# Output bias on the residual rows by an accumulating transfer from GpSimd, in place of two row products a group

## Chip, cores and metric

One core of one Trainium2 chip. The metric is the device time of one execution in microseconds (us); the times shown are three runs of the kernel before and one profiled execution of it.

## What is computed

8192 tokens (16 x 512) of 128 floats. Both branches read the same normalised rows, and both are added to the input:

```
xn = layernorm(x)
q, k, v = xn @ w + b                  16 heads of 8, window of 7 tokens
attn = softmax(q . k_window * scale) over the window
ffn  = top-2 of 8 experts: sum gate * 2 * gelu(xn @ W1[e].T) @ W2[e].T
out  = x + (attn(v_window) @ w_o + b_o) + ffn
```

`b_o`, a row of 128 numbers that is the same for every token, is the output bias that this change moves.

## The kernel before, in words

Each of the 128 partitions holds 64 consecutive tokens, and the program goes through them in 8 groups of 8 tokens a partition (`GROUPS`, `GROUP`), each in two halves of 4. The order on each engine is written out by hand; engines meet through semaphores. `X` holds all input rows (64 x 128 floats a partition) from the start, and the results are added into it in place and stored from it.

For group n: ScalarE normalises the rows (`normalise`, L502), PE transposes them (`transposes`, L1019), ScalarE and VectorE (DVE) split them into a high and a low part, PE projects them to v, k, q and the gate logits (`project`, L1051) and computes the experts' hidden values (`hidden`, L1117), ScalarE applies gelu into `hid` (L572). DVE picks the two best experts of each token (`choose`, L805), GpSimd makes the two gates (`weigh`, L421), PE turns them (`gates_T`, L1140) and ScalarE copies them out (`gates_in`). SyncE writes them to DRAM and broadcasts them from there into `spread_gates` by four transfers of 512 KB, two for each half (`spread_out`, L324 to L340). GpSimd multiplies `hid` by them (`gated`, L446, four operations a half). PE multiplies the result by `W2` into the bank `ybank` (`experts_out`, L1103). DVE does the attention: `products` (L847), a sum, softmax, `weighted` (L908); PE transposes and sums its result (`attention_out`, L1150) and adds the projection to the same bank (`project_out`, L1172). ScalarE copies the bank to `y_sb` and GpSimd adds it to `X` (`result`, L415); SyncE stores the group (`store`, L342). For the last group DVE adds straight from the bank (`last_result`, L920).

The main loop's body t works on several groups at once: attention and experts' output of group t, hidden values of t + 1, projection of t + 2, normalisation of t + 3. GpSimd's body t is, in this order: `gated(t, 0)`, `weigh(t + 1)`, `gated(t, 1)` (for t = 1 `weigh` comes first), `result` of group t - 1 and `scale_group(t + 4)`. SyncE's queue is in order too: `store(n - 2)` stands ahead of `spread_out(n)`, so a store that waits for its results holds back the gates' transfers behind it.

The bias before: `bias_r` is a tile of zeros but for row 0, which holds the rounded bias repeated 4 times, and row 32, which holds what the rounding left. GpSimd makes both at the start (L475 to L478) from two small transfers (L311). A product with a tile of ones then puts the bias into all 128 rows of the bank, ahead of the experts' 16 products:

```
nc.tensor.matmul(ybank[h][:], ones_r[:], bias_r[:], start=True, stop=False, skip_group_check=True)
```

Of the kernel before, what the change touches and what calls it, by code (L numbers as in the profile page):

```python
# [13 lines left out]
P = 128  # L14
# [78 lines left out]
def attention_and_experts(nc, x, w_proj, b_proj, w1, wo, bo, w2, const, out):  # L93
# [6 lines left out]
    with ExitStack() as ctx:  # L100
        def sb(name, shape, dt=f32):
            return ctx.enter_context(nc.sbuf_tensor(name, shape, dt))
# [17 lines left out]
        w2_sb = sb("w2_sb", [P, CHUNKS, DIM])  # L120
        bias_r = sb("bias_r", [P, HD], f32r)
        ones_r = sb("ones_r", [P, P], f32r)

# [32 lines left out]
        gates = sb("gates", [P, P])  # L156
        gT = sb("gT", [GW, P])
        gates_dram = nc.dram_tensor("gates_dram", (EXPERTS, GROUP * P), f32, kind="Internal").ap()

# [17 lines left out]
        last_one = early(0, 1, P)  # L177
        bias_raw = early(0, 64, HD)
        bias_hi = early(1, 64, HD).bitcast(f32r)
        halo_xn = early(1, P, HALO, DIM)  # L180
# [48 lines left out]
        s_w1_lo = sem("s_w1_lo")  # L229
        s_bias_hi = sem("s_bias_hi")  # L230
        s_bias_r = sem("s_bias_r")
        s_stat0 = sem("s_stat0")
# [41 lines left out]
        s_y = sem("s_y")  # L274
        s_y_sb = sem("s_y_sb")
        s_res = sem("s_res")
        s_last = sem("s_last")
# [19 lines left out]
        def _(sp):  # L297
# [9 lines left out]
            for a, b in ((0, P - 16), (P - 16, P - 1)):  # L307
                src = x_tok[(a + 1) * PER:(b + 1) * PER, :].rearrange("(p j) h -> p j h", j=PER)
                sp.dma_start(XH[a:b, REACH:HALO, :], src[:, 0:REACH, :]).then_inc(s_halo, 16)
            for row in (0, 32):  # L310
                sp.dma_start(bias_raw[row:row + 1, :], bass.AP(bo.tensor, 0, [[0, 1], [0, HALF], [1, DIM]]))\  # L311
                    .then_inc(s_bias, 16)
            for n in range(1, GROUPS):
# [46 lines left out]
        def _(pool):  # L360
# [50 lines left out]
            def scale_group(n):  # L411
                scale_and_shift(group_rows, GROUP, s_rstd, NORM_STEPS * (n - EARLY), (s_stat, n - EARLY + 1), s_norm,
                                used=(s_xn, n))

            def result(t, h):  # L415
                pool.wait_ge(s_y_sb, 2 * t + h + 1)
                xs = X[:, bass.ds(t * GROUP + h * HALF, HALF), :]
                nc.gpsimd.tensor_tensor(xs, xs, y_sb[h][:].rearrange("p (j n) -> p j n", j=HALF),  # L418
                                        ALU.add).then_inc(s_res, 1)
# [36 lines left out]
            def body(t):  # L456
                pool.wait_ge(s_top, TOP_STEPS * min(t + 2, GROUPS))
                if t == 1:
                    weigh(t + 1)
                gated(t, 0)  # L460
                if t > 1 and active(t + 1):
                    weigh(t + 1)
                gated(t, 1)
                for h in range(2):
                    result(t - 1, h)
                if active(t + 4):
                    scale_group(t + 4)
# [3 lines left out]
            inverse_root(2, halo_rows, 0, HALO)  # L471
            pool.wait_ge(s_pow, 3)
            pool.wait_ge(s_bias, 16 * 2)
            pool.wait_ge(s_zero, 3)
            nc.gpsimd.tensor_copy(bias_r[0:1, :], bias_raw[0:1, :]).then_inc(s_bias_r, 1)  # L475
            nc.gpsimd.tensor_copy(bias_hi[32:33, :], bias_raw[32:33, :]).then_inc(s_bias_hi, 1)
            pool.wait_ge(s_bias_hi, 1)
            nc.gpsimd.tensor_tensor(bias_r[32:33, :], bias_raw[32:33, :], bias_hi[32:33, :].bitcast(f32),  # L478
                                    ALU.subtract).then_inc(s_bias_r, 1)
            pool.wait_ge(s_bias_r, 2)  # L480
            inverse_root(3, group_rows, 0, GROUP)
# [6 lines left out]
            weigh(1)  # L488
            inverse_root(6, group_rows, 0, GROUP)
            for t in range(1, GROUPS):  # L490
                body(t)
# [209 lines left out]
        def _(dve):  # L701
            nc.vector.memset(bias_r[:].bitcast(f32), 0.0).then_inc(s_zero, 1)
            nc.vector.memset(gates[:], 0.0).then_inc(s_zero, 1)
            nc.vector.memset(ones_r[:].bitcast(f32), 1.0).then_inc(s_zero, 1)
            nc.vector.memset(xn[:, :, FREE:DIM], 1.0).then_inc(s_one, 1)
# [214 lines left out]
            def last_result(h):  # L920

                t = GROUPS - 1
                dve.wait_ge(s_y, 2 * t + h + 1)
                xs = X[:, t * GROUP + h * HALF:t * GROUP + (h + 1) * HALF, :]
                nc.vector.tensor_tensor(xs, xs, ybank[h][:].rearrange("p (j n) -> p j n", j=HALF),
                                        ALU.add).then_inc(s_last, 1)
# [64 lines left out]
            choose(0)  # L991
            dve.wait_ge(s_bias_r, 2)
            products(0, 0)
# [24 lines left out]
        def _(pe):  # L1018
# [84 lines left out]
            def experts_out(t, h):  # L1103

                pe.wait_ge(s_hidg, 2 * CHUNKS * t + (h + 1) * CHUNKS)
                if past(t, 1):
                    pe.wait_ge(s_y_sb, 2 * t + h - 1)
                nc.tensor.matmul(ybank[h][:], ones_r[:], bias_r[:], start=True, stop=False, skip_group_check=True)
                for j in range(HALF):
                    for m in range(CHUNKS):  # L1110
                        last = nc.tensor.matmul(ybank[h][:, j * DIM:(j + 1) * DIM],  # L1111
                                                hid[:, h * CHUNKS + m, j * P:(j + 1) * P],
                                                w2_sb[:, m, :],
                                                start=False, stop=False, skip_group_check=True)
                last.then_inc(s_w2, 1)
# [119 lines left out]
            pe.wait_ge(s_w2_scaled, 1)  # L1235
            pe.wait_ge(s_bias_r, 2)
            project(2, 0)
# [52 lines left out]
```

## Time and profile before

| What | Value |
|---|---|
| Median of 3 runs | 275.15 us (274.77 to 275.65) |
| The profiled execution's own time | 275.66 us |
| Its span, first to last instruction | 273.8 us |
| Granted clock of PE, mean of the span | 0.994 of full |
| Busy: PE, DVE, ScalarE, GpSimd | 92%, 94%, 61%, 53% |
| DMA, mean over the span | 99 GB/s, 27.12 MB |

The profile gives, for each engine, its busy time and, ahead of each operation, how long the engine was idle and what released it. A wait for several semaphores is put down to the one that the profile saw last. The chain is the work that ended last, followed backwards. The DMA share is the mean busy share of the core's 16 transfer engines. In rows, POOL is GpSimd, ACT is ScalarE, SPq is SyncE's queue, PEld is PE's weight load. A number after x counts operations.

### The profile page before, as it was taken

To read this page: it belongs to the slowest core of one execution; us is meant where nothing else is said; L and a number is where in the kernel's file an instruction comes from. 1 tells how busy PE (TensorE), PEld (TensorE's weight loads), DVE (VectorE), ACT (ScalarE), POOL (GpSimd) and SP (SyncE) were. 2 spreads that over 40 slices of the span, in tenths; PEclk is the share of its full clock that TensorE was granted. 3 is DMA by queue.
4 is the path that set the end of the run, shared out by engine and by line. 5 is a ranking of instruction groups with operands and counts; after the bars stand their busy time and mean duration, and the time that the engine had idled before them with its cause. 6 is when DMAs were issued, how large, how long until landed. Compare 5 with 4: busy or idle time off the path is not lost.

```text
span 273.8 us, 5107 instructions
## 1 busy us (share of the span) xinstructions
PE 252.4 (92%) x1826; PEld 233.0 (85%) x1826; DVE 257.3 (94%) x513; ACT 167.3 (61%) x441; POOL 144.8 (53%) x174
## 2 busy tenths in 40 slices
PE   3988976999999999999999999999999999799595
PEld 3576866888999899988998899988998999699585
DVE  4979989999999999999999999999999999999992
ACT  1499985785469565867568756867554644453100
POOL 2634227921896289459935777037912594079000
PEclk9999999999999999999999999999999999999979
DMA  7644297003902850295027601490039202860102
GB/s 230 200 151 153 88 161 147 2 0 91 212 13 84 192 117 0 85 195 111 2 83 185 123 0 56 103 218 16 1 124 211 54 4 81 170 140 2 77 0 77
DMA packets 13399, 27.12 MB, mean 99 GB/s; under 512 B 1079, under 2 KB 2750, under 8 KB 13374
## 3 DMA queue, kind: packets, MB, share of 16 engines
q1 hardware_dynamic: 12940, 26.15, 39.4%
q10 hardware_dynamic: 434, 0.65, 0.7%
q8 instruction: 14, 0.23, 0.4%
q14 instruction: 11, 0.09, 0.1%
HBM read 22.34 MB, written 4.46 MB: 98 GB/s over the span
## 4 chain that ended last, share of the span: by engine, by line
PE 68%; DMA 15%; DVE 12%; POOL 2%; issue 1%; SPq 1%; ACT 0%; POOLq 0%; ACTq 0%; DVEq 0%
PE chain L1167 19%; PE ybank L1111 16%; PE front L1135 10%; DMA X<-in_x_dram 10%; PE front L1048 6%; PE chain L1092 5%; PE ybank L1175 4%; DMA spread_gates<-gates_dram 3%; PE chain L1135 3%; DVE prod L847 3%; DVE qbank L854 3%; PE front L1033 2%; PE chain L1048 2%; POOL hid L453 2%; DVE prod L908 2%; DMA gates_dram<-gT 2%
## 5 line engine op out<-in xcount | busy, mean ns | idle before, releaser
L453 POOL TENSOR_TENSOR hid<-hid,spread_gates 128x512 f32<-128x512 f32 x64 | 80.1, 1283 | 48.6 <-DMA spread_gates<-gates_dram 27.1
L847 DVE TENSOR_TENSOR prod<-qbank,KV 128x3584 f32<-128x3584 f32 x16 | 62.2, 3889 | 1.9 <-PE chain L1167 1.6
L908 DVE TENSOR_TENSOR prod<-qbank,KV 128x3584 f32<-128x3584 f32 (+1 forms) x22 | 62.3, 2864 | 0.0
L1111 PEld LDWEIGHTS ybank<-w_sb,hid 128*128 128x128 f32 x512 | 59.7, 192 | 0.7
L1111 PE MATMUL ybank<-w_sb,hid 128*128 128x128 f32 x512 | 59.7, 275 | 0.0
L1167 PE MATMUL chain<-const_sb,prod 128*128 128x128 f32 x448 | 53.4, 278 | 5.7 <-DVE prod L908 4.9
L1167 PEld LDWEIGHTS chain<-const_sb,prod 128*128 128x128 f32 x448 | 51.0, 144 | 8.0 <-DVE prod L908 4.0
L572 ACT ACTIVATE hid<-front 128x512 f32<-128x512 f32 x48 | 27.5, 594 | 8.2 <-PE front L1135 6.1
L854 DVE TENSOR_REDUCE qbank<-prod 128x448 f32<-128x3584 f32 x8 | 31.2, 3894 | 0.2
L601 ACT ACTIVATE oT_sb<-chain 128x512 f32<-128x512 f32 x16 | 9.6, 598 | 28.0 <-PE chain L1167 28.0
L1092 PE MATMUL chain<-const_sb,prod 128*128 128x128 f32 x192 | 22.7, 275 | 0.0
L1092 PEld LDWEIGHTS chain<-const_sb,prod 128*128 128x128 f32 x192 | 22.2, 192 | 0.1
L595 ACT ACTIVATE qbank<-qbank 128x448 f32<-128x448 f32 x16 | 8.4, 528 | 21.6 <-DVE qbank L890 21.2
L1135 PE MATMUL front<-x_hi,w_lo 128*128 128x512 f32 x48 | 20.6, 430 | 0.7 <-ACT hid L572 0.5
L408 POOL TENSOR_TENSOR group_rstd<-group_rstd,const_sb 128x8 f32<-128x8 f32 (+1 forms) x6 | 8.6, 1432 | 21.8 <-DVE group_rstd L735 21.8
L1048 PE MATMUL front<-wp_lo,x_hi 128*128 128x392 f32 x48 | 17.1, 356 | 3.0 <-DVE x_lo L795 1.7
L556 ACT ACTIVATE KV<-front 128x256 f32<-128x256 f32 x48 | 18.7, 389 | 1.4 <-PE front L1048 1.4
L511 ACT ACTIVATE xn<-X,group_shift,group_rstd 128x127 f32<-128x127 f32 x48 | 19.1, 513 | 0.0
L1135 PE MATMUL front<-x_lo,w_hi 128*128 128x512 f32 x48 | 19.1, 397 | 0.0
L1135 PE MATMUL front<-x_hi,w_hi 128*128 128x512 f32 x48 | 18.9, 394 | 0.0
L418 POOL TENSOR_TENSOR X<-X,oT_sb 128x512 f32<-128x512 f32 x14 | 17.7, 1282 | 0.0
L1175 PE MATMUL ybank<-w_out,oT_sb 128*128 128x128 f32 x128 | 16.8, 275 | 0.0
(146 smaller groups left out, 485.0 us busy)
## 6 DMA issues: line engine op xcount, KB each, us to landing
spread_gates<-gates_dram SPq DMA_DIRECT2D x32, 512.0 KB, 9.2
X<-in_x_dram SPq DMA_DIRECT2D x7, 512.0 KB, 3.5
out_dram<-X SPq DMA_DIRECT2D x7, 512.0 KB, 2.7
X<-in_x_dram SPq DMA_DIRECT2D x2, 256.0 KB, 4.1
out_dram<-X SPq DMA_DIRECT2D x2, 256.0 KB, 2.0
prod<-in_x_dram SPq DMA_DIRECT2D x2, 168.0 KB, 4.8
prod<-in_w_dram ACTq DMA_DIRECT2D x1, 256.0 KB, 5.6
w_sb<-in_w_dram SPq DMA_DIRECT2D x1, 256.0 KB, 3.8
```

The costliest lines, as they stand in the source:

```text
L453: nc.gpsimd.tensor_tensor(hid[:, i, :], hid[:, i, :], spread_gates[:, m, h * HD:(h + 1) * HD], ALU.mult).then_inc(s_hidg, 1)
L511: last = act.activation(xn[:, j, 0:FREE], X[:, bass.ds(n * GROUP + j, 1), 0:FREE], ACT.Identity, bias=shift[:, j:j + 1], scale=rstd[:, j:j ...
L572: act.activation(hid[:, i, :], rounds[i % 3][:], ACT.Gelu).then_inc(s_hid, 1)
L847: nc.vector.tensor_tensor(prod[h][:], spread(qbank[h][:, 0:1], [0, WINDOW], [1, HD]), windows(K0, slot), ALU.mult).then_inc(s_qk, 1)
L854: nc.vector.tensor_reduce(qbank[1][:, 0:HALF * WH], spread(prod[1][:, 0, 0:1], [HEAD_DIM, HALF * WH], [1, HEAD_DIM]), AX, ALU.add).then_in ...
L908: last = nc.vector.tensor_tensor(spread(prod[h][:, 0, first * DIM:first * DIM + 1], [HD, WINDOW], [HEAD_DIM, pairs], [1, HEAD_DIM]), sprea ...
L1048: last = nc.tensor.matmul(bank[:, 0:width], a, b[:, 0:width], start=i == 0, stop=i == 2)
L1092: last = nc.tensor.matmul(chain[0][:, c * P:(c + 1) * P], p, ident, is_transpose=True, start=d == 0, stop=d == HEAD_DIM - 1)
L1111: last = nc.tensor.matmul(ybank[h][:, j * DIM:(j + 1) * DIM], hid[:, h * CHUNKS + m, j * P:(j + 1) * P], w2_sb[:, m, :], start=False, stop ...
L1135: last = nc.tensor.matmul(rounds[i % 3][:], a[:, m * P:(m + 1) * P], c[:, h * HALF:(h + 1) * HALF, :], start=a is w1_lo, stop=a is w1_hi a ...
L1167: last = nc.tensor.matmul(chain[h][:, j * P:(j + 1) * P], prod[h][:, k, j * DIM:(j + 1) * DIM], ident, is_transpose=True, start=k == 0, st ...
L1175: last = nc.tensor.matmul(ybank[h][:, j * DIM:(j + 1) * DIM], oT_sb[h][:, j * P:(j + 1) * P], w_out[:], start=False, stop=True, skip_group ...
```

## The change

The bank no longer gets the bias. At the start one transfer writes `b_o` eight times into a DRAM tensor `bias_dram` of 8 x 128 floats. For each group n an accumulating transfer, issued from GpSimd, reads these 4 KB for every partition and adds them to the 8 rows of the group in `X` (`add_bias`). It waits until the group's rows are loaded and normalised. The residual add of a group (`result`, `last_result`) waits for the group's transfer. Groups 0 to 2 are issued one after the other before GpSimd's body 1; group t + 2 is issued in body t, between `result` and `scale_group`. The tiles, the semaphores and the waits of the bias before are gone, and the experts' first product of a half now starts the bank.

```diff
@@ sync
-            for row in (0, 32):
-                sp.dma_start(bias_raw[row:row + 1, :], bass.AP(bo.tensor, 0, [[0, 1], [0, HALF], [1, DIM]]))\
-                    .then_inc(s_bias, 16)
+            sp.dma_start(bias_dram, bass.AP(bo.tensor, 0, [[0, GROUP], [1, DIM]])).then_inc(s_bias, 16)
@@ gpsimd
+            def add_bias(n):
+
+                pool.wait_ge(s_xn, n + 1)
+                if n == 0:
+                    for h in range(2):
+                        pool.wait_ge(s_x0[h], 16)
+                else:
+                    pool.wait_ge(s_x, 16 * n)
+                if n == 0:
+                    pool.wait_ge(s_bias, 16)
+                nc.gpsimd.dma_start(X[:, n * GROUP:(n + 1) * GROUP, :].rearrange("p j n -> p (j n)"),
+                                    bass.AP(bias_dram.tensor, 0, [[0, P], [1, GROUP * DIM]]), accum_op=ALU.add)\
+                    .then_inc(s_biased[n], 16)
+
             def result(t, h):
+                if h == 0:
+                    pool.wait_ge(s_biased[t], 16)
...
                 for h in range(2):
                     result(t - 1, h)
+                if active(t + 2):
+                    add_bias(t + 2)
                 if active(t + 4):
                     scale_group(t + 4)
...
-            pool.wait_ge(s_pow, 3)
-            pool.wait_ge(s_bias, 16 * 2)
-            pool.wait_ge(s_zero, 3)
-            nc.gpsimd.tensor_copy(bias_r[0:1, :], bias_raw[0:1, :]).then_inc(s_bias_r, 1)
-            nc.gpsimd.tensor_copy(bias_hi[32:33, :], bias_raw[32:33, :]).then_inc(s_bias_hi, 1)
-            pool.wait_ge(s_bias_hi, 1)
-            nc.gpsimd.tensor_tensor(bias_r[32:33, :], bias_raw[32:33, :], bias_hi[32:33, :].bitcast(f32),
-                                    ALU.subtract).then_inc(s_bias_r, 1)
-            pool.wait_ge(s_bias_r, 2)
...
+            for n in range(3):
+                add_bias(n)
             for t in range(1, GROUPS):
                 body(t)
@@ vector
-            nc.vector.memset(bias_r[:].bitcast(f32), 0.0).then_inc(s_zero, 1)
-            nc.vector.memset(ones_r[:].bitcast(f32), 1.0).then_inc(s_zero, 1)
...
@@ tensor
-                nc.tensor.matmul(ybank[h][:], ones_r[:], bias_r[:], start=True, stop=False, skip_group_check=True)
                 for j in range(HALF):
                     for m in range(CHUNKS):
...
-                                                start=False, stop=False, skip_group_check=True)
+                                                start=j == 0 and m == 0, stop=False, skip_group_check=True)
```

GpSimd's order at the start of the main loop, before. The first row is the last `inverse_root`, then come `weigh(2)`, the eight products of `gated(1, 0)` and `gated(1, 1)`, `result` of group 0 and the first step of `scale_group(5)`:

```order
L408 TENSOR_TENSOR group_rstd<-group_rstd,const_sb 128x8
L427 TENSOR_TENSOR g_first<-g_exp,const_sb 128x8
L427 TENSOR_TENSOR g_first<-g_first,const_sb 128x8
L427 TENSOR_TENSOR g_second<-g_exp,g_first 128x8
L427 TENSOR_TENSOR g_sel<-g_sel,g_first 128x64
L427 TENSOR_TENSOR g_sel<-g_sel,g_second 128x64
L442 TENSOR_TENSOR gates<-g_sel 128x8x8
L453 TENSOR_TENSOR hid<-hid,spread_gates 128x512 x8
L418 TENSOR_TENSOR X<-X,oT_sb 128x512 x2
L371 TENSOR_TENSOR group_mean<-group_st 128x8
```

The same place with the change (line numbers are those of the changed kernel):

```order
L402 TENSOR_TENSOR group_rstd<-group_rstd,const_sb 128x8
L419 DMA X<-bias_dram 128x1024 x3
L437 TENSOR_TENSOR g_first<-g_exp,const_sb 128x8
L437 TENSOR_TENSOR g_first<-g_first,const_sb 128x8
L437 TENSOR_TENSOR g_second<-g_exp,g_first 128x8
L437 TENSOR_TENSOR g_sel<-g_sel,g_first 128x64
L437 TENSOR_TENSOR g_sel<-g_sel,g_second 128x64
L452 TENSOR_TENSOR gates<-g_sel 128x8x8
L463 TENSOR_TENSOR hid<-hid,spread_gates 128x512 x8
L428 TENSOR_TENSOR X<-X,oT_sb 128x512 x2
L419 DMA X<-bias_dram 128x1024
L365 TENSOR_TENSOR group_mean<-group_st 128x8
```

Three transfers now stand ahead of `weigh(2)`, and one between `result` and `scale_group`; each later body has one there too, up to body 5.

On PE, the output of the experts of group 0 and the first hidden values of group 1, before:

```order
L1048 MATMUL front<-wp_hi,x_hi 128x392
L1108 MATMUL ybank<-bias_r,ones_r 128x512
L1111 MATMUL ybank<-w_sb,hid 128x128 x16
L1135 MATMUL front<-x_hi,w_lo 128x512
L1135 MATMUL front<-x_lo,w_hi 128x512
```

and with the change:

```order
L1052 MATMUL front<-wp_hi,x_hi 128x392
L1114 MATMUL ybank<-w_sb,hid 128x128 x16
L1138 MATMUL front<-x_hi,w_lo 128x512
L1138 MATMUL front<-x_lo,w_hi 128x512
```

One product of 512 columns is gone ahead of the experts' products, here and at the 15 other halves.

## Rows read from the trace of the kernel before

**Rows 1.** The page: busy time of each engine, and the chain that ended last.

```profile
PE 252.4 (92%) x1826; PEld 233.0 (85%) x1826; DVE 257.3 (94%) x513; ACT 167.3 (61%) x441; POOL 144.8 (53%) x174
...
PE 68%; DMA 15%; DVE 12%; POOL 2%; issue 1%; SPq 1%; ACT 0%; POOLq 0%; ACTq 0%; DVEq 0%
```

**Rows 2.** Busy time by stretch: PE, PEld, DVE, ACT, POOL, granted clock, DMA share, GB/s.

```profile
109.55:139.51 29.96, 29.81 (x224) 28.02 (x223) 29.74 (x54) 20.80 (x55) 21.71 (x30) 1.00 0.40 90
```

**Rows 3.** Timeline of DVE: start, length, operation, idle before it and its releaser.

```profile
65.21 3.89 DVE L847 TENSOR_TENSOR prod<-qbank,KV 128x3584 f32<-128x3584 f32 x1 [0.68 <-PE chain L1167]
...
130.34 3.89 DVE L847 TENSOR_TENSOR prod<-qbank,KV 128x3584 f32<-128x3584 f32 x1
...
188.93 1.29 DVE L795 TENSOR_TENSOR x_lo<-front,x_hi 128x512 fp32r<-128x512 f32 x2 [0.63 <-ACT x_hi L528]
...
218.82 3.89 DVE L847 TENSOR_TENSOR prod<-qbank,KV 128x3584 f32<-128x3584 f32 x1 [0.56 <-PE chain L1167]
```

**Rows 4.** Timeline of GpSimd (POOL), from the end of the start to body 3.

```profile
60.81 1.65 POOL L408 TENSOR_TENSOR group_rstd<-group_rstd,const_sb 128x8 f32<-128x8 f32 x1 [4.54 <-DVE group_rstd L735]
68.67 0.20 POOL L427 TENSOR_TENSOR g_first<-g_exp,const_sb 128x8 f32<-128x8 f32 x1 [6.21 <-ACT g_exp L607]
...
77.37 5.00 POOL L453 TENSOR_TENSOR hid<-hid,spread_gates 128x512 f32<-128x512 f32 x4 [0.24 <-DMA spread_gates<-gates_dram]
82.32 2.52 POOL L418 TENSOR_TENSOR X<-X,oT_sb 128x512 f32<-128x512 f32 x2
...
96.55 5.00 POOL L453 TENSOR_TENSOR hid<-hid,spread_gates 128x512 f32<-128x512 f32 x4 [6.00 <-ACT hid L572]
...
104.53 0.33 POOL L442 TENSOR_TENSOR gates<-g_sel 128x64 f32<-128x64 f32 x1
...
123.66 2.54 POOL L453 TENSOR_TENSOR hid<-hid,spread_gates 128x512 f32<-128x512 f32 x2 [3.13 <-ACT hid L572]
```

**Rows 5.** SyncE's queue, issues of the broadcast; below, the page's row on them.

```profile
63.67 3.24 SPq L339 DMA_DIRECT2D spread_gates<-gates_dram  x4
...
87.84 3.18 SPq L339 DMA_DIRECT2D spread_gates<-gates_dram  x4
...
spread_gates<-gates_dram SPq DMA_DIRECT2D x32, 512.0 KB, 9.2
```

**Rows 6.** The chain in order of time, around bodies 1 and 2: start, length, what.

```profile
79.56 0.23 PE ybank L1108
...
83.36 0.24 PE ybank L1108
...
105.10 0.14 PE chain L1148
```

**Rows 7.** Busy time by stretch, columns as in rows 2, around the broadcasts and a store.

```profile
63.60:68.00 4.40, 4.06 (x35) 3.66 (x34) 3.72 (x2) 2.66 (x4) 0.00 (x0) 1.00 0.44 101
...
68.00:72.00 4.00, 4.00 (x39) 4.00 (x38) 4.00 (x5) 2.68 (x6) 2.94 (x6) 1.00 1.01 234
85.50:87.30 1.80, 1.80 (x17) 1.75 (x17) 1.80 (x1) 1.78 (x4) 0.74 (x4) 1.00 0.82 309
87.30:92.00 4.70, 4.70 (x26) 3.86 (x25) 4.56 (x29) 2.50 (x5) 2.81 (x7) 1.00 0.33 91
```

**Rows 8.** The chain in order of time, group 0's experts.

```profile
48.08 0.50 PE ybank L1108
...
55.15 0.23 PE ybank L1108
```

**Rows 9.** Timeline of DVE and of GpSimd at the start.

```profile
4.44 0.87 DVE L748 BATCH_NORM_STATS2 group_st<-X 128x6 f32<-128x128 f32 x4 [2.60 <-DMA X<-in_x_dram]
...
16.05 1.64 POOL L408 TENSOR_TENSOR group_rstd<-group_rstd,const_sb 128x8 f32<-128x8 f32 x1 [1.59 <-DVE group_rstd L735]
```

**Rows 10.** PE behind its longest late gap, and the granted clock after it.

```profile
260.56 1.65 PE L1167 MATMUL chain<-const_sb,prod 128*128 128x128 f32 x11 [3.51 <-DVE prod L908]
...
262.00:266.00 4.00, 4.00 (x23) 3.90 (x22) 4.00 (x5) 0.22 (x1) 0.00 (x0) 0.57 0.00 0
```

More of the change, by code:

```diff
@@ L120, in attention_and_experts @@
         w2_sb = sb("w2_sb", [P, CHUNKS, DIM])
-        bias_r = sb("bias_r", [P, HD], f32r)
-        ones_r = sb("ones_r", [P, P], f32r)
         def row_buffers(name, count):
@@ L157, in attention_and_experts @@
         gT = sb("gT", [GW, P])
+        bias_dram = nc.dram_tensor("bias_dram", (GROUP, DIM), f32, kind="Internal").ap()
         gates_dram = nc.dram_tensor("gates_dram", (EXPERTS, GROUP * P), f32, kind="Internal").ap()
@@ L177, in attention_and_experts @@
         last_one = early(0, 1, P)
-        bias_raw = early(0, 64, HD)
-        bias_hi = early(1, 64, HD).bitcast(f32r)
         halo_xn = early(1, P, HALO, DIM)
@@ L229, in attention_and_experts @@
         s_w1_lo = sem("s_w1_lo")
-        s_bias_hi = sem("s_bias_hi")
-        s_bias_r = sem("s_bias_r")
         s_stat0 = sem("s_stat0")
@@ L275, in attention_and_experts @@
         s_y_sb = sem("s_y_sb")
+        s_biased = [sem(f"s_biased{n}") for n in range(GROUPS)]
         s_res = sem("s_res")
@@ L922, in last_result @@
                 t = GROUPS - 1
+                if h == 0:
+                    dve.wait_ge(s_biased[t], 16)
                 dve.wait_ge(s_y, 2 * t + h + 1)
@@ L991, in _ @@
             choose(0)
-            dve.wait_ge(s_bias_r, 2)
             products(0, 0)
@@ L1235, in _ @@
             pe.wait_ge(s_w2_scaled, 1)
-            pe.wait_ge(s_bias_r, 2)
             project(2, 0)
```

## The prediction

> **What bounds the kernel now.** I first read the busy shares and the chain that ended last [rows 1]. TensorE (PE) and VectorE (DVE) are both above 90% busy, and the chain lies on PE for 68%. That looks as if every PE instruction removed were time gained. So I next read one pass of the main loop, which I call body t after the program's t [rows 2]: from 109.55 to 139.51, 29.96 us, PE is busy 29.81 and DVE 29.74. Neither has slack, so the chain could as well have been drawn along DVE. Then I read where DVE waits in the middle of the program, since DVE also starts the last operation: 0.68 us at 65.21 for PE, 0.63 at 188.93 for ScalarE's copy of what PE transposed, 0.56 at 218.82 for PE [rows 3]. These are all that a lighter PE can give back; the waits near the end follow transposes that stay.
>
> The third view is GpSimd's timeline [rows 4]. GpSimd has idle time, but a loop runs through it: the residual add ends at 84.84 (82.32 + 2.52), which releases the store and, behind it on SyncE's queue, the write of the gates and their broadcast at 87.84 [rows 5]; its first half lands before 96.55, where the product with the gates starts. The view names ScalarE there, but 87.84 plus the broadcast's 9.2 us to landing [rows 5] fits: GpSimd waits there for the broadcast. Then come the new gates, ready at 104.86 (104.53 + 0.33), which PE takes at 105.10 [rows 6]. That is a slack of 0.24 us. One turn, 96.55 to 123.66, takes 27.1 us, less than the 29.96 of a body, so later bodies have more room. Last I read how full the transfer engines are [rows 7].
>
> **The change, part by part.** *Removed on PE*: 16 products, two a group. In the chain each costs 0.23 us [rows 6], 0.46 a body. The first stands there with 0.50 [rows 8], but the next product would pay for the start instead, so I count 0.23. The pair of group 0 lies between GpSimd's release at 48.08 and DVE's wait at 65.21: DVE gains 0.46 of its 0.68. Each pair after it takes another 0.46 us from PE's body; by 188.93 four pairs have, so the waits of 0.63 and 0.56 are gone. Everything else that PE sheds, DVE's own work hides. With nothing added, the gain is 0.46 + 0.63 + 0.56 = 1.65 us.
>
> *Removed at the start*: two fills on DVE; it then waits 2.60 us for the first rows anyway [rows 9]: nothing. Two casts and a subtraction on GpSimd; behind them it waits 1.59 us for DVE, up to 16.05 [rows 9]: nothing. One small transfer less on SyncE, whose next load waits for the rows of group 0: nothing.
>
> *Added on GpSimd*: eight issues. The trace has no transfer issued from GpSimd. The nearest row is SyncE's, four issues of the broadcast in 3.24 us [rows 5], 0.8 each; I take a third more, 1.1 us. Below, zero. Above: three issues follow each other at 62.46 (60.81 + 1.65), where GpSimd then idles 6.21 us [rows 4]. So nothing is lost up to 2.1 us an issue. In the next body the issue falls in idle time of 6.00 us [rows 4]. I count nothing.
>
> *Added on the transfer engines*: eight accumulating transfers of 512 KB. No row has one. Prices in time of all 16 engines: a plain transfer of that size, the store, fills 0.82 of 1.80 us, 309 GB/s being 556 KB with the gates in it; scaled to 524 KB, 1.4 us. The broadcast reads at 234 GB/s at a share of 1.01, 2.3 us per 524 KB [rows 7]. An accumulating transfer reads the bias and the rows and writes one of them. Its price is at least a plain 1.4; reading twice at the plain pace is 2.8; a broadcast read plus a plain one is 3.7. I take 2.8, as the bias is read in 4 KB pieces like the stores and not in the broadcast's 2 KB. The Trainium skill (Collectives: The Full Stack, "The bandwidth ceiling: the fold count and why AG ≠ RS ≠ AR") says that a reduce costs more not for its add but because it reads two sources; by that the price is twice a copy's, and no run here has shown it yet. The skill's DMA: Bandwidth & Descriptors ("Anatomy of one DMA — SWDGE (gpsimd) path") puts the variable part of a transfer issued from GpSimd at bytes over 436 GB/s, an estimate of 1.2 us here; by that the sum would be the one of rival two.
>
> *Where they collide*. The first three are issued from 62.5 on, and SyncE's broadcast for body 1 at 63.67 [rows 5]. From 63.6, when the first can have been issued (62.46 + 1.1), to 68 the engines have 4.4 x (1 - 0.44) = 2.5 us of room, and from 68 to 72 none [rows 7]. So the second half of the broadcast lands 3 x 2.8 - 2.5 = 5.9 us later. GpSimd, which already waits 0.24 us for it at 77.37 [rows 4], starts its four products at 83.3 and ends at 88.3. PE needs them at 83.36 less 0.69 [rows 6] and waits 5.6 us. The next loop starts that late, and there the fourth accumulate meets the gates' small write and the broadcast. From 87.3 to 92 the share is 0.33 [rows 7], so there is room for 3.1 us, 3.4 with what the store leaves before, and that suffices, but the small write can stand behind up to 2.8 us of accumulate. I take 1.0, with ends 0 and 2.8. Call x the sum, by which the gates at 104.86 are late: 6.9 us.
>
> PE takes them x - 0.24 later than before. Two bias products fewer follow, so PE is x - 0.70 late at 130.3, and DVE, which in the row at 130.34 [rows 3] starts right behind PE's transposes, is as late. Later the waits of 0.63 and 0.56 go. The change in all is **x - 1.89**, so x = 1.9 us decides the sign. With 6.9 it is +5.0 us. Afterwards the loop takes 27.1 + 1.0, under a body's 29.96, and costs nothing more. PE's clock: after a gap of 3.51 us the granted clock was 0.57 of full in the mean from 262 to 266 [rows 10], so mostly the lower level of 1.2 GHz, which loses 1.7 us; the forecast wait of 5.6 us may do the same. PE's own work from 83.36 to 105.10 is 21.7 us, the loop's (82.37 to 104.86) is 22.5 + 1.0, so those 1.7 us nearly fit. I count zero.
>
> The sum is made against the profiled execution, 275.66 us (273.8 of span); the median of the runs is 275.15, 0.5 lower. 275.66 + 5.0 = 280.7, less 0.5: **280.2 us**.
>
> **The rivals.** *One, faster*: the accumulates do not push the broadcast, because the engines overlap two queues or serve the broadcast first; then x is under 0.24 and the time 275.15 - 1.65 = 273.5. For it: no row shows two loaded queues, so a share of 1.01 may hide waiting that another queue can fill. Against: at that share the broadcast moves 234 GB/s, and the store 309, so a third more at most is to be had. Chance 0.28.
>
> *Two, no change*: an accumulate costs what a plain transfer does, 1.4 us. Then x = 3 x 1.4 - 2.5 = 1.7 and the change -0.2: 275.0. It is decided by one read instead of two. Chance 0.14. The Trainium skill's bytes over 436 GB/s (the section named above) lands beside this rival: with an estimate of 1.2 us, x is 1.1 and the change -0.8 us.
>
> *Three, dearer*: an accumulate costs twice my price, 5.6 us. Then the broadcast is 14.3 late, the fourth finds 3.4 us of room for 5.6 and adds 2.2 + 1.0, so x = 17.5, the loop becomes 30.3 us, longer than a body, for three bodies: 15.6 + 1.0 = 16.6 us, 291.8. Chance 0.10.
>
> *Four, slower by the issue*: GpSimd's issues are held up behind DVE. If each of the three waited out one of DVE's products of 3.9 us [rows 3], GpSimd would reach the gates' first step at 74.2 instead of 68.67, 5.5 us late, end its second four products at 87.6 instead of 82.37 and give x = 5.2, +3.3 us: 278.5. It decides from (6.2 + 0.24 + 1.9) / 3 = 2.8 us an issue on. Against it: DVE's long operations read one tile from PSUM and one from SBUF [rows 3]. Chance 0.06. The Trainium skill's SBUF — State Buffer ("SBUF: two separate sides") says that while DVE runs an operation in a two-port mode, GpSimd cannot write the descriptors of its transfer; that is this rival as a rule, and no row here shows such a wait.
>
> *The forecast*, a price between 2.0 and 4.5 us with x between 3.6 and 13: 0.42.
>
> **How the numbers follow.** A measurement of this kernel can tell about 0.3%, 0.8 us. Forecast, three and four are slower: 0.58. Two is the same: 0.14. One is faster: 0.28. The forecast's own bounds: 2.3 us (the broadcast's pace for the whole) gives x = 5.4 and 278.7; 3.7 us gives 8.6, the fourth adds up to 2.0, x = 10.6, +8.7, 283.9. The range takes in rival one below, 273.5 less the 0.3 by which a median may miss, and a price just above 3.7, 285: 273.2 to 285.0; what is left out is most of rival three.
>
> **What would show it.** In the changed profile: no bias product before the experts' products; three GpSimd transfers near 62.5, an accumulate of 4 KB a piece lasting about twice the store's pieces; the broadcast of body 1 landing near 83 instead of 77; a PE wait of about 5 us before the second half of experts' products in body 1 for GpSimd; the 29.96 us of later bodies kept; DVE's waits at 188.93 and 218.82 gone. If that PE wait is absent and DVE's first wait shrinks to 0.2, rival one holds. If GpSimd shows gaps of over 3 us at its issues while the transfer engines are idle, it is rival four. If every body grows, the accumulate is dearer than I think.

## The result, and the profile after

Six executions of the changed kernel have a median of 286.02 us (285.38 to 288.07), six of the kernel before 275.02 (274.77 to 275.69): ratio 1.040, interval 1.037 to 1.043. **The change is 11.0 us slower**; 5.0 were forecast, and 286.0 lies above the range. The profiled execution has a span of 284.2 us against 273.8, granted clock 0.982. Here and below, medians are over all executions of a kernel; the ratios are over its fast ones, which leaves out one execution (e_again's of 283.69), so a ratio need not be the quotient of two medians.

The page of the changed kernel, to be held against [rows 1]: busy shares, one queue, the chain by engine and by line, and three rows on transfers (count, KB each, median us from issue to landing).

```profile
PE 252.4 (89%) x1810; PEld 232.7 (82%) x1810; DVE 257.3 (91%) x511; ACT 167.9 (59%) x441; POOL 148.8 (52%) x179
...
q0 software_dynamic: 1152, 4.19, 8.0%
...
DMA 32%; POOL 26%; PE 14%; DVE 12%; ACT 8%; issue 4%; SPq 2%; POOLq 0%; ACTq 0%; DVEq 0%
DMA spread_gates<-gates_dram 21%; POOL hid L463 17%; DMA gates_dram<-gT 10%; PE chain L1170 5%; POOL X L428 4%; POOL g_first L437 3%; DVE qbank L857 3%; PE ybank L1114 3%; PE front L1138 2%; SPq L333 2%; DVE prod L850 1%; DMA X<-in_x_dram 1%; ACT hid L577 1%; PE chain L1138 1%; ACT KV L561 1%
...
spread_gates<-gates_dram SPq DMA_DIRECT2D x32, 512.0 KB, 9.4
X<-bias_dram POOLq DMA_DIRECT2D x8, 512.0 KB, 6.4
...
gates_dram<-gT SPq DMA_DIRECT2D x8, 32.0 KB, 5.1
```

PE was 68% of the chain and is 14%; the transfers have 32% and GpSimd 26%. The kernel changed its bound: from PE and DVE, both full, to the loop of GpSimd and SyncE. The queue q0 holds the eight accumulates: 8.0% of 284.2 us is 22.7, so each takes **2.84 us of all 16 engines** (forecast 2.8). The last row is the one to look at, and this is the same row on the page before:

```profile
gates_dram<-gT SPq DMA_DIRECT2D x8, 32.0 KB, 2.5
```

The gates' small write takes twice as long to land, though its bytes are the same. Where that stands is seen in the chain of the changed kernel, in order of time (start, length, what):

```profile
62.49 0.57 SPq L333
...
64.43 18.80 DMA spread_gates<-gates_dram
...
83.36 0.45 POOL hid L463
...
88.31 2.46 POOL X L428 x2
...
90.78 0.37 SPq L338
...
91.26 5.49 DMA gates_dram<-gT
...
96.77 0.59 SPq L333
...
97.41 7.52 DMA spread_gates<-gates_dram
...
105.08 5.01 POOL hid L463 x4
```

First link: the broadcast for body 1, pushed by the three accumulates, releases GpSimd at 83.36 (77.37 in [rows 4]). Second link: from the gates' write at 91.26 to the broadcast at 96.77 are 5.5 us. GpSimd's timeline shows what collided with it:

```profile
62.85 2.88 POOL L419 DMA_DIRECT2D X<-bias_dram  x3
...
74.69 5.02 POOL L463 TENSOR_TENSOR hid<-hid,spread_gates 128x512 f32<-128x512 f32 x4 [3.85 <-DMA spread_gates<-gates_dram]
83.36 4.95 POOL L463 TENSOR_TENSOR hid<-hid,spread_gates 128x512 f32<-128x512 f32 x4 [3.65 <-DMA spread_gates<-gates_dram]
...
90.70 0.88 POOL L419 DMA_DIRECT2D X<-bias_dram  x1
...
105.08 5.01 POOL L463 TENSOR_TENSOR hid<-hid,spread_gates 128x512 f32<-128x512 f32 x4 [9.36 <-DMA spread_gates<-gates_dram]
...
135.17 5.01 POOL L463 TENSOR_TENSOR hid<-hid,spread_gates 128x512 f32<-128x512 f32 x4 [7.06 <-DMA spread_gates<-gates_dram]
...
165.62 5.01 POOL L463 TENSOR_TENSOR hid<-hid,spread_gates 128x512 f32<-128x512 f32 x4 [7.02 <-DMA spread_gates<-gates_dram]
```

The accumulate is issued at 90.70, the store and the gates' write 0.1 and 0.6 us behind it: all wait for the same residual adds. One turn is 30.1 us (105.08 to 135.17), then 30.45; it was 27.1 [rows 4]. PE's timeline, waits of body 1 and the gates:

```profile
79.77 3.84 PE L1114 MATMUL ybank<-w_sb,hid 128*128 128x128 f32 x32 [1.42 <-POOL hid L463]
88.36 6.38 PE L1114 MATMUL ybank<-w_sb,hid 128*128 128x128 f32 x32 [4.75 <-POOL hid L463]
...
113.45 0.33 PE L1151 MATMUL chain<-const_sb,gates 128*128 128x128 f32 x1 [0.80 <-POOL gates L452]
```

The second 32 products take 6.38 us where 32 took 3.84 just before. The stretches, columns as in [rows 2], say why:

```profile
88.36:92.00 3.64, 3.64 (x17) 3.64 (x18) 3.54 (x29) 0.00 (x0) 3.64 (x6) 0.50 0.13 46
92.00:96.00 4.00, 4.00 (x24) 3.73 (x24) 2.86 (x1) 0.53 (x1) 3.17 (x9) 0.79 0.97 220
...
143.55:173.97 30.42, 29.53 (x220) 27.61 (x220) 30.16 (x54) 20.92 (x55) 19.71 (x29) 1.00 0.48 106
```

Behind the wait of 4.75 us the granted clock was 0.50, the level of 1.2 GHz. The last row is a later body: PE's 29.53 us now stand in 30.42, as long as the loop's turn. DVE, against [rows 3]:

```profile
102.03 3.89 DVE L850 TENSOR_TENSOR prod<-qbank,KV 128x3584 f32<-128x3584 f32 x1 [7.17 <-PE chain L1170]
...
138.40 3.89 DVE L850 TENSOR_TENSOR prod<-qbank,KV 128x3584 f32<-128x3584 f32 x1
...
197.60 1.29 DVE L798 TENSOR_TENSOR x_lo<-front,x_hi 128x512 fp32r<-128x512 f32 x2 [0.63 <-ACT x_hi L533]
...
228.02 3.89 DVE L850 TENSOR_TENSOR prod<-qbank,KV 128x3584 f32<-128x3584 f32 x1 [0.57 <-PE chain L1170]
```

DVE is 8.1 us late at its product at 138.40 (130.34 before), 9.2 at 228.02 (218.82), and the span is 10.4 longer. The 0.63 us that should have gone are still there.

### The profile page after: what moved, and what is told of

The parts are those of the page before. It is cut to its first block, busy times and chain, and to the rows that moved or that the text cites. A ratio compares the mean times of both kernels' runs of the same rounds, so it can differ in the third digit from the quotient of the medians.

```text
span 284.2 us, 5091 instructions
## 1 busy us (share of the span) xinstructions
PE 252.4 (89%) x1810; PEld 232.7 (82%) x1810; DVE 257.3 (91%) x511; ACT 167.9 (59%) x441; POOL 148.8 (52%) x179
## 4 chain that ended last, share of the span: by engine, by line
DMA 32%; POOL 26%; PE 14%; DVE 12%; ACT 8%; issue 4%; SPq 2%; POOLq 0%; ACTq 0%; DVEq 0%
DMA spread_gates<-gates_dram 21%; POOL hid L463 17%; DMA gates_dram<-gT 10%; PE chain L1170 5%; POOL X L428 4%; POOL g_first L437 3%; DVE qbank L857 3%; PE ybank L1114 3%; PE front L1138 2%; SPq L333 2%; DVE prod L850 1%; DMA X<-in_x_dram 1%; ACT hid L577 1%; PE chain L1138 1%; ACT KV L561 1%
## 5 line engine op out<-in xcount | busy, mean ns | idle before, releaser
L1114 PE MATMUL ybank<-w_sb,hid 128*128 128x128 f32 x512 | 62.1, 283 | 7.3 <-POOL hid L463 7.3
L1114 PEld LDWEIGHTS ybank<-w_sb,hid 128*128 128x128 f32 x512 | 61.0, 199 | 8.4 <-POOL hid L463 8.2
L857 DVE TENSOR_REDUCE qbank<-prod 128x448 f32<-128x3584 f32 x8 | 31.1, 3894 | 0.2
L1096 PE MATMUL chain<-const_sb,prod 128*128 128x128 f32 x192 | 22.7, 275 | 0.0
```

What stands on the lines that cost most here:

```text
L857: nc.vector.tensor_reduce(qbank[1][:, 0:HALF * WH], spread(prod[1][:, 0, 0:1], [HEAD_DIM, HALF * WH], [1, HEAD_DIM]), AX, ALU.add).then_in ...
L1096: last = nc.tensor.matmul(chain[0][:, c * P:(c + 1) * P], p, ident, is_transpose=True, start=d == 0, stop=d == HEAD_DIM - 1)
```

## The experiments

Sixteen runs, each on the same chip as runs of the kernel before, ratios against those. The last column is the median over a run's eight writes. In the expectations, the kernel "with all moved" is c_all_moved, and the one with "the early burst" is e_bodies_moved.

| Run | Median us | Ratio (interval) | Gates' write to landing, us |
|---|---|---|---|
| the change | 286.02 | 1.040 (1.037 to 1.043) | 5.1 |
| a_no_bias | 274.54 | 0.998 (0.996 to 1.000) | 2.5 |
| b_one_row | 278.96 | 1.010 (1.005 to 1.015) | 4.2 |
| f_plain_copy | 285.39 | 1.034 (1.028 to 1.041) | 4.9 |
| c_all_moved | 273.77 | 0.993 (0.990 to 0.996) | 2.5 |
| d_start_moved | 279.69 | 1.014 (1.010 to 1.018) | 5.2 |
| e_bodies_moved | 282.34 | 1.021 (1.015 to 1.027) | 2.5 |
| g_behind_gates | 294.03 | 1.064 (1.060 to 1.069) | 2.5 |
| c_again | 274.28 | 0.993 (0.989 to 0.996) | 2.5 |
| i_filled_wait | 283.08 | 1.025 (1.020 to 1.031) | 2.5 |
| j_write_first | 282.13 | 1.025 (1.018 to 1.032) | 1.8 |
| k_burst_two | 279.38 | 1.012 (1.006 to 1.018) | 2.5 |
| l_moved_write_first | 274.20 | 0.992 (0.989 to 0.996) | 2.1 |
| m_filled_short | 279.16 | 1.014 (1.010 to 1.017) | 2.5 |
| e_again | 279.57 | 1.017 (1.011 to 1.023) | 2.5 |
| n_change_filled | 287.40 | 1.042 (1.037 to 1.047) | 5.2 |
| change_again | 285.51 | 1.036 (1.033 to 1.039) | 5.2 |

**a_no_bias**: only the removal. The output has no bias at all.

```diff
-                if active(t + 2):
-                    add_bias(t + 2)
...
-            for n in range(3):
-                add_bias(n)
```

> Leaves the output bias out altogether: neither the products nor the accumulating transfers are there. Theory (collision: the transfers of GpSimd's queue take turns with SyncE's, hold back the broadcast of body 1 and in every body the small write of the gates, so that the loop residual add - gates' write - broadcast - product with gates takes 30.4 us instead of 27.1): all of the loss is the transfers', so this kernel shows only the gain of the 16 products, forecast 1.65 us: 273.4. Rival (something in the removal itself, the experts' first product starting the bank or PE running ahead): still slower than before, up to 286.

1.1 us gained at the median, with an interval of 0 to 1.2 us; the forecast 1.65 lies a little outside it. The removal gains at most that and loses nothing, so the loss of the change is what it added.

**b_one_row**: each accumulate takes in one of the group's eight rows, 512 bytes a partition; the other seven get no bias.

```diff
-                nc.gpsimd.dma_start(X[:, n * GROUP:(n + 1) * GROUP, :].rearrange("p j n -> p (j n)"),
-                                    bass.AP(bias_dram.tensor, 0, [[0, P], [1, GROUP * DIM]]), accum_op=ALU.add)\
+                nc.gpsimd.dma_start(X[:, n * GROUP, :],
+                                    bass.AP(bias_dram.tensor, 0, [[0, P], [1, DIM]]), accum_op=ALU.add)\
```

> The eight accumulating transfers stay at their places, but each adds the bias to one of the group's eight rows only (512 B a partition instead of 4 KB; seven of eight rows get no bias). Theory: an eighth of the bytes, pieces far shorter than 0.33 us, so the gates' write and the broadcast are held back by under 0.5 us: 273.4 to 274.6, turns of the loop 27.1 to 27.6. Rival (GpSimd's issue, 0.87 us each, its latency to the first piece, or the residual add waiting for the transfer): the number of issues and waits is the same, so 285 to 286.

A miss: 278.96 against 273.4 to 274.6. An eighth of the bytes still costs 1% (4.4 us more than a), and the gates' write takes 4.2 us instead of 2.5. In the records of the transfers, the 128 short pieces (0.066 us each in the mean, so 0.53 us of the 16 engines) stretch the gates' 64 pieces over 1.9 us (90.03 to 91.92); before they lie within 0.35 us (87.04 to 87.40). The engines' time doesn't explain that.

**f_plain_copy**: the same transfers without the add, so that the rows of `X` are overwritten and the input is missing from the output.

```diff
-                                    bass.AP(bias_dram.tensor, 0, [[0, P], [1, GROUP * DIM]]), accum_op=ALU.add)\
+                                    bass.AP(bias_dram.tensor, 0, [[0, P], [1, GROUP * DIM]]))\
```

> As the change, but the transfers overwrite the rows with the bias instead of adding to them (the input is left out of the output). Theory: a piece costs about 0.16 us instead of 0.33, the same places: the broadcast of body 1 is held back about half as long (3 us), the gates' write by 1.5, turns of the loop 28.6, under a body's 29.96: 276 to 278. Rival (the time depends on a second queue being there and not on its pieces' length): 285 to 286.

A miss. A plain 4 KB piece takes 0.159 us (median) where an accumulating one takes 0.327, and yet the kernel is nearly as slow and the gates' write as late (4.9). Rival two, in which a plain price gives no change, would have failed even with its price right.

**c_all_moved**: the same eight accumulates, each issued where the transfer engines are idle.

```diff
             gated(0, 0)
+            add_bias(0)
             gated(0, 1)
+            add_bias(1)
             weigh(1)
...
-            for n in range(3):
-                add_bias(n)
...
                 if t > 1 and active(t + 1):
                     weigh(t + 1)
+                if t > 1:
+                    add_bias(t)
                 gated(t, 1)
...
-                if active(t + 2):
-                    add_bias(t + 2)
```

> The full accumulating transfers, issued where the transfer engines are idle: group 0 between the two halves of GpSimd's products of body 0, group 1 behind them, groups 2 to 7 in body t between the gates' making (weigh) and the second half of the products. Theory: no collision with broadcast, store or gates' write; GpSimd's turn grows by 0.87 to 28.0 us, under a body: 273.4 to 274.2, faster than both kernels. Rival (issue time or the residual add's wait is what costs): 280 or more, with turns above 29.96.

Faster than either kernel. It ran again beside the next three:

> The kernel with all accumulates moved into idle stretches of the transfer engines, run once more beside the three others. Theory: 273.8, 0.993 of the kernel before. If the first run was chance: 275, 0.997 to 1.0.

0.993 both times. SyncE's queue in c_again:

```profile
85.12 0.37 SPq L338 DMA_DIRECT2D out_dram<-X  x1
85.59 0.47 SPq L324 DMA_DIRECT2D gates_dram<-gT  x1
88.14 3.32 SPq L333 DMA_DIRECT2D spread_gates<-gates_dram  x4
```

From write to broadcast 2.55 us, with all accumulates in the program. So neither their number nor their bytes lose the time by themselves; it is their places.

**d_start_moved** and **e_bodies_moved**, one place each. d has the start of c, and in the loop one accumulate where the change has it (`add_bias(t + 1)` behind `result`); e has the change's burst of three ahead of body 1, and later ones one a body behind `weigh`.

```diff
d  -                if active(t + 2):
d  -                    add_bias(t + 2)
d  +                if active(t + 1):
d  +                    add_bias(t + 1)
...
e  +                if t > 1 and active(t + 1):
e  +                    add_bias(t + 1)
e                   gated(t, 1)
```

> Groups 0 and 1 get their bias before body 1, between the products with the gates, when the transfer engines are idle; groups 2 to 7 get it one a body in the place where the change puts it, behind the two residual adds. Theory (two separate losses: a burst that pushes the broadcast of body 1, and 3.0 us in each later turn because the accumulate meets the gates' small write): no push, so the second loop starts near 96.1, but each of its turns with an accumulate takes 30.4 us, and the last 27.1. Five turns of 30.4 instead of a mean of 29.0 in the kernel with all moved: 7 us over that kernel's 273.8, so 281. Rival (the long turns are a consequence of body 1's push, and an accumulate alone in that place costs nothing): turns of 29.0 and 274.

> The three accumulates before body 1 stay as in the change; the later ones go one a body behind the gates' computation, when the transfer engines are idle. Theory: body 1 is pushed as in the change (GpSimd's second four products end at 88.3, PE waits 4.8 us for them), the gates' write and its broadcast are 2.5 us apart again, the loop starts near 102, and its turns of 27 us fit under PE's body: 273.8 + 5.2 = 279. Rival (the push alone explains the change, since PE never gets rid of it): 285 to 286.

SyncE's queue in d_start_moved:

```profile
83.16 0.37 SPq L338 DMA_DIRECT2D out_dram<-X  x1
83.63 0.47 SPq L324 DMA_DIRECT2D gates_dram<-gT  x1
89.12 3.31 SPq L333 DMA_DIRECT2D spread_gates<-gates_dram  x4
```

5.5 us again, from body 1 on and without any burst: the loop's loss stands alone. Chips differ, so the losses are better added as ratios, each less c_again's 0.993: the loop costs 0.021, the burst 0.028 (0.024 in e_again, below), and both together, in the change, 0.047 (0.043 in change_again). Within the intervals of the table, the two add up. d came out 1.3 under my number, e 3.3 over it; PE's clock is the subject of i and m for that reason.

**g_behind_gates**: the change, with GpSimd waiting for the gates' write before it issues.

```diff
                 if active(t + 2):
+                    pool.wait_ge(s_gates_out, 16 * (t + 2))
                     add_bias(t + 2)
```

> As the change, but GpSimd waits until the gates' small write has landed before it issues the accumulates of groups 3 to 7. Theory one (the transfer engines' time is what counts, whichever transfer it falls on): gates' write and broadcast 2.5 us apart again, but the broadcast lands up to 2.8 us later; the turn stays at 30 us or more and the time at 284 to 286. Theory two (only the small write suffers, because its landing is waited for before four issues): the broadcast is not delayed, turns are 27.5 and the time is 279 to 280.

Worse than both theories. Its chain, to be held against that of the change:

```profile
91.06 2.48 DMA gates_dram<-gT
...
93.55 0.59 SPq L333
...
94.19 11.47 DMA spread_gates<-gates_dram
```

The write is free again (2.48), but the first half of the broadcast takes 11.47 in place of 7.52: 3.0 us won, 4.0 lost, and the turns are 31.1 to 32.4 us. Theory two is gone: beside the broadcast the accumulate costs more, not less. So the small write is where the change loses its time, but it is not the only transfer that an accumulate there would hold.

**j_write_first** and **l_moved_write_first**: the same edit on the change and on c_all_moved.

```diff
             for n in range(GROUPS):
+                spread_out(n)
                 if n >= 2:
                     store(n - 2)
-                spread_out(n)
```

> The change with one edit on SyncE: the gates' small write and their broadcast are queued ahead of the store of the group before instead of behind it. The write then leaves before the residual adds end, so before the accumulate of that body is issued. Theory: the write lands 2.3 us after its issue, the turn of GpSimd's loop falls under PE's body, and only body 1's push is left: 282, as with the later accumulates moved. Rival (an accumulate holds whatever goes on beside it, now the broadcast's pieces): turns of 30 and 285 to 286.

> All accumulates in idle stretches, and the gates' write and broadcast ahead of the store on SyncE. Theory: PE and DVE set the time there and not GpSimd's loop, so nothing changes beyond 0.3%: 274.0, 0.993. If the loop still costs something, 272 to 273.

j does with SyncE's queue what e does with GpSimd's: the write (issued at 83.14, in front of the residual adds) lands in the median after 1.8 us, and the time falls by 3.9 us, to 282.13, near e's 282.34. The accumulates still stand where the change has them. But j undoes more than the meeting, as SyncE's and GpSimd's queues in j show:

```profile
88.23 3.29 SPq L333 DMA_DIRECT2D spread_gates<-gates_dram  x4
90.56 0.87 POOL L419 DMA_DIRECT2D X<-bias_dram  x1
```

The broadcast too now leaves before the residual adds end, so their 2.5 us, the store and the write are out of the loop, and GpSimd's next products start at 97.05 in place of 105.08. So j is a second remedy and by itself no proof that the meeting was the cause; that stands on the chain (5.49 us where 2.5 were) and on d, e and c. In l the same edit gives nothing more; the loop isn't the bound there.

**k_burst_two**: e with the bias of group 0 between `gated(0, 0)` and `gated(0, 1)`, so two in the burst.

> As the kernel with the early burst and the later accumulates moved, but group 0 gets its bias earlier too, so the burst before body 1 has two accumulates. Theory (the push is the engines' time: n accumulates of 2.8 us less 2.5 us of room): 3.1 us of push instead of 5.9, so PE waits 2 us instead of 4.8 before its second half of products, and the time is 279.5 or, if the clock stays up, 277. Rival (the push comes from two queues side by side and hardly from their bytes, as the plain copies suggest): push above 5 us and 281 to 282.

279.38, as forecast, but e_again, with three accumulates in the burst, has 279.57, so the time does not tell two from three. The trace does, and the push was not the forecast one: the last piece of body 1's broadcast ends at 82.56 us in k and 84.09 in e, but k's broadcast began 0.55 later (65.62, 65.07). Against c_again, GpSimd's second four products start 84.69 - 77.63 = 7.1 us late with three accumulates. Per accumulate that is 2.4 us, and no room is left over.

**i_filled_wait** and **m_filled_short**: e with products of constant tiles in PE's waits of body 1.

```diff
+                if t == 1:
+                    pe.wait_ge(s_y_sb, 2 * t + h - 1)
+                    for _ in range((5, 11)[h]):
+                        nc.tensor.matmul(ybank[h][:, 0:DIM], ident, w2_sb[:, 0, :],
+                                         start=True, stop=True, skip_group_check=True)
                 pe.wait_ge(s_hidg, 2 * CHUNKS * t + (h + 1) * CHUNKS)
```

This is m; i has 38 of them, for h = 1 alone.

> As the kernel with the early burst and the later accumulates moved, with 38 products of one fixed pair of tiles on PE, into a bank that is started anew right behind them, in the wait of 4.8 us in body 1. Theory (PE's own path sets the end there: its waits of 1.5 and 4.8 us and 2.8 us for 32 products at half the clock add up to the 8 to 9 us by which that kernel is longer than the one with all moved): the clock stays up, the experts' 32 products take 3.6 us in place of 6.4, and the time falls by 2.8 us, from 282.3 to 279.5, ratio 1.013. Rival (my forecast's step: the lost clock is hidden by GpSimd's loop): 282.3, 1.021.

Inconclusive: each product counts twice, 76 of them ran 8.65 us where a wait of some 3 was left, and what the clock gave back the fillers took.

> The fillers again, short enough this time: each of the fixed products counts twice on PE (0.23 us), so 5 stand ahead of the first half of the experts' products of body 1 and 11 ahead of the second, 1.1 and 2.5 us, inside the waits of 1.5 and 4.8. Theory (PE's path through body 1 sets the end, and the half clock is 2.8 us of it): the 32 products take near 3.6 us in place of 6.4, and the time is 279.5, 2.8 under the same kernel without fillers on this chip. Rival (the lost clock is hidden by GpSimd's loop): no difference between the two. If the remaining gap of 2.3 us alone brings the clock down, the run says nothing and the products take 6.4 still.

> The kernel with the early burst and the later accumulates moved, run beside the one with fillers. Theory: 282.3, 1.021.

PE in m_filled_short:

```profile
79.93 1.28 PE L1112 MATMUL ybank<-w_sb,const_sb 128*128 128x128 f32 x10
81.53 3.84 PE L1119 MATMUL ybank<-w_sb,hid 128*128 128x128 f32 x32 [0.33 <-POOL hid L463]
85.21 2.62 PE L1112 MATMUL ybank<-w_sb,const_sb 128*128 128x128 f32 x22
90.16 3.84 PE L1119 MATMUL ybank<-w_sb,hid 128*128 128x128 f32 x32 [2.33 <-POOL hid L463]
```

The second 32 products take 3.84, not 6.4. The medians alone (279.16, 279.57) would say "no difference", but the nine executions of e fall in two groups: four of 279.1 to 279.6, at a mean granted clock of 0.982 or 0.988, and five of 281.5 to 283.7, four of them at 0.976. All six of m stand at 0.994, five of them from 278.9 to 279.7 and one at 281.3. So without the loop's loss, the half clock of body 1 is likely worth some 3 us where it comes, and it seems not to come in each execution. This is read from the groups, since only two of the nine executions of e have a trace, and both of these are of the longer group; it is not shown that the clock alone parts the groups, as m's one execution of 281.3 has the full clock.

**n_change_filled** and **change_again**: the same fillers in the change.

> The change itself with the short fillers in PE's waits of body 1. Theory (with the accumulates in the loop, GpSimd's gates at 113.4 are the later of the two, and the lost clock of body 1 is hidden by them, as the prediction counted): the experts' products of body 1 take 3.8 us in place of 6.4, PE then waits some 2 to 3 us for the gates, and the time stays at 285 to 286, 1.04. Rival (the lost clock lengthens the change too): 283, 1.03.

> The change as it stands, beside the one with fillers. Theory: 286.0, 1.040, mean granted clock 0.976 to 0.982.

No gain: 287.40 (285.37 to 289.00) against 285.51 (284.59 to 286.57), though n's clock is 0.993 or 0.994 in four of five executions. In n PE waits for the gates:

```profile
114.99 0.33 PE L1156 MATMUL chain<-const_sb,gates 128*128 128x128 f32 x1 [3.12 <-POOL gates L452]
```

In the profiles of the change without fillers PE waits there too, behind a body 1 with the half clock: 0.80 us, and 3.10 in change_again. So even with the clock lost, GpSimd's gates come last. From the burst's issue to that product the profiled n takes 50.5 us (64.49 to 114.99), as the change does (50.6, from 62.85 to 113.45): the fillers gain nothing. Why n's median is 1.9 us higher is open.

## Why the prediction was wrong

**The step that failed is the small write behind the accumulate: "I take 1.0, with ends 0 and 2.8".** It is 3.0 us (5.5 from write to broadcast, 2.5 before), past even its upper end. The bounds counted time of the transfer engines, and b and f show that the delay doesn't go by that: an eighth of the bytes holds the landing 1.7 us, a plain copy of half the price 2.4. The wrong size was then carried into a second step, "the loop takes 27.1 + 1.0, under a body's 29.96, and costs nothing more". It takes 30.1 to 30.5 us and is over the body, so it is the bound until the last turn. That step was closer than it looked: DVE alone is busy 29.74 us of a body [rows 2], and 27.1 + 2.8, the step's own upper end, is already over that. The sum, by its terms:

| Term | Forecast | Measured |
|---|---|---|
| gates' lateness x | 6.9 | 113.39 - 104.86 = 8.5 |
| DVE late at the product of 130.34 | x - 0.70 = 6.2 | 8.1 |
| from there to the end | -1.2 | 10.4 - 8.1 = +2.3 |
| sum | +5.0 | +10.4 of span |

1.9 us of the miss lie in body 1 and 3.5 behind it, where the loop is longer than the body and the two waits of DVE that were to go are still there. Between the medians the change is 11.0.

**The push was named rightly and its number met partly by luck.** GpSimd was to end its four products at 88.3 and ended at 88.31. But in that execution the broadcast was issued 1.2 us earlier than in the one before (62.49; 63.67 in [rows 5]), so it was pushed by 7.2 us and not by 5.9; against c_again it is 7.1. "Room of 2.5 us" was wrong: the first accumulating piece is on the engines at 67.78, 4.9 us after its issue, when that room was over. And 3 x 2.8 was too much, as the two queues side by side lose less than the sum of their times: 2.4 us each. PE was to wait once, for 5.6 us; the first half of the broadcast was pushed too, so PE waited 1.42 and then 4.75.

**The price was right**: 2.84 us of 16 engines by the page, 0.327 us a piece against 0.159 for a plain one of 4 KB. The Trainium skill (Collectives: The Full Stack, "The bandwidth ceiling: the fold count and why AG ≠ RS ≠ AR") gives the reading of a second source as the reason that a reduce costs twice a copy; the pieces agree. But f says that the price decided little.

**The clock was counted at zero, and that holds** for the change, where PE still waits for the gates behind it (0.80 and 3.10 us) and n gains nothing. In e it is likely worth some 3 us in about half of the executions.

**The rivals.** One (no push) and two (plain price, no change) fell with the push and with f. Three had the mechanism that came true behind body 1, a loop longer than a body, at 30.3 us a turn, but from a price of 5.6 us that nothing has. Four: an issue in the changed kernel takes 0.96 us in the burst, beside DVE's products, and 0.86 to 0.88 later, and no wait stands before it; forecast 1.1.

**The removal** was sized about right: 1.65 us forecast, 1.1 in a (0 to 1.2), 1.5 to 1.9 in c, if its accumulates cost nothing.

## What to carry to other kernels

A transfer is costed by whom it meets, and not by its bytes alone: look for the small transfer that something waits for before it goes on, and keep a bulky one from leaving in the same microsecond. Here both were released by the same residual adds, which made the meeting certain in every turn. To put the bulky one just behind the small one was worse (g): it then met the broadcast. Ask of a loop that isn't the bound how much it may grow (here 29.96 - 27.1 = 2.9 us at most, and 2.6 by DVE's busy time), and let the upper end of an unknown cost be tried against that margin. Moving the eight issues to places where the engines idle turned 1.040 into 0.993 with the same bytes and the same instructions.

## What was not expected of the hardware

- **The small write alternates with the other queue's pieces.** In the changed kernel each of the 16 engines has, in the mean, 4 pieces of the gates' write (512 bytes, 0.03 us each when alone) and 8 of the accumulate. The store ahead of the write isn't held: its last piece ends 2.3 us behind its issue (93.10), 2.4 before. The gates' 64 pieces go out between 93.68 and 96.11, the accumulate's between 93.02 and 96.73. The Trainium skill (DMA: Bandwidth & Descriptors, "Queues, rings and completion order") says that an engine goes round its queues and drains a whole packet of one, typically 9 to 17 descriptors, before it turns to the next. By that rule an engine's four small pieces would leave together. In the change they don't, and the measurement decides: the records show a gates' piece at 94.11, an accumulating one at 94.15, then 94.45 and 94.49, 94.80 and 94.84, 95.15 and 95.19, one of each in turn, and the 64 are spread over 2.4 us. In f they do leave in fours (94.28, 94.30, 94.32 and 94.35 are one), all between 94.28 and 95.39, as that rule has it. The records name no engine; which pieces share one is read from starts that follow an end within 0.04 us.
- **A transfer issued from GpSimd reaches the engines late**: 2.3 us behind its issue in the change's loop (90.70 to 93.02), 1.6 to 1.9 in c, 4.9 for the first of three in a row, 4.65 in g, where the broadcast fills the engines (93.82 to 98.47). What it waits for in the burst was not tried. An accumulate lands 5.2 us after its issue in c and 6.4 in the change, in the median.
- **Why a 64 KB accumulate holds a 32 KB write by 1.7 us** (b) is open; 0.53 us of engine time isn't it. Whether it would be the same from another engine's queue was not tried.
- **A wait of 4.7 to 4.8 us on PE** in body 1 went with the half clock for 6.8 us in the profiles of the change, e and e_again; in j, with 4.67 us, for 3.4, and in k, with 4.18 us, for 3.4. In m, with 11 filling products (22 as PE counts them) in it and 2.33 us left idle, the clock stayed at full.
